# First loads put in the order of their reading, waits moved to the first reader, register loads spread over the tiles

**Profiler page.** How to read it: one execution, slowest core, us unless ns; L and a number is a source line. 1 busy time by engine, 2 the same in 40 slices (tenths; PEclk the granted TensorE clock), 3 DMA queues, 4 the chain that set the end, 5 groups by cost and what they waited for, 6 DMA issues and landing times.

```text
span 551.6 us, 6729 instructions; the slowest of 8 cores (547.2 to 551.6 us)
## 1 busy us (share of the span) xinstructions
PE 493.5 (89%) x2064; PEld 325.6 (59%) x2064; DVE 406.4 (74%) x612; ACT 257.1 (47%) x426; POOL 348.1 (63%) x327
## 2 busy tenths in 40 slices
PE   4877867999999999685999999998999899889796
PEld 3644533655656554234776777776676567657675
DVE  0689997888898988575589868676767588856434
ACT  0342523443525343223455566554455744436896
POOL 3339855999999999920356676868475647465000
PEclk8899988999999999897799999999999999989899
DMA  8801100100101001000000000000000000000001
GB/s 227 266 1 39 38 1 1 39 2 37 39 1 38 1 0 38 3 0 0 0 1 1 1 1 2 1 1 0 2 1 1 0 2 1 1 1 2 0 1 38
DMA packets 3074, 11.42 MB, mean 21 GB/s; under 512 B 416, under 2 KB 1008, under 8 KB 2784
## 3 DMA queue, kind: packets, MB, share of 16 engines
q1 hardware_dynamic: 2448, 9.84, 5.8%
q10 hardware_dynamic: 288, 0.66, 0.4%
q0 software_dynamic: 304, 0.50, 0.4%
HBM read 10.47 MB, written 0.52 MB: 20 GB/s over the span
## 4 chain that ended last, share of the span: by engine, by line
PE 66%; DVE 18%; issue 6%; ACT 4%; POOL 3%; DMA 2%; DVEq 0%; ACTq 0%; POOLq 0%
PE bank L1187 10%; PE bank L1346 8%; PE bank L1348 8%; PE bank L1347 8%; PE bank L1208 6%; PE bank L1377 3%; PE bank L1113 2%; PE bank L1098 2%; DMA shape_c<-in_shape_c 2%; DVE work L1924 2%; DVE work L1916 2%; PE bank L1269 1%; PE bank L1556 1%; DVE work L1628 1%; PE bank L1242 1%
## 5 line engine op out<-in xcount | busy, mean ns | idle before, releaser
L641 POOL TENSOR_TENSOR h_lo<-work,h_hi 128x512 fp32r<-128x512 f32 x81 | 104.4, 1292 | 110.7 <-ACT h_hi L877 99.7
L961 ACT ACTIVATE work<-bank,vec 128x512 f32<-128x512 f32 x81 | 55.7, 688 | 88.8 <-PE bank L1348 88.4
L1916 DVE SCALAR_TENSOR_TENSOR work<-bank,vec,work 128x512 f32<-128x512 f32 x72 | 54.0, 750 | 36.8 <-ACT work L961 27.5
L1346 PE MATMUL bank<-t_hi,w_lo 128*128 128x512 f32 x162 | 79.2, 489 | 0.0
L526 POOL TENSOR_TENSOR work<-work 128x1024 f32<-128x1024 f32 x23 | 61.4, 2689 | 15.9 <-ACT work L709 9.5
L1348 PE MATMUL bank<-t_hi,w_hi 128*128 128x512 f32 x162 | 65.7, 406 | 0.0
L1347 PE MATMUL bank<-t_lo,w_hi 128*128 128x512 f32 x162 | 65.7, 405 | 0.0
L1924 DVE TENSOR_TENSOR work<-work,bank 128x512 f32<-128x512 f32 x72 | 49.4, 687 | 18.6 <-PE bank L1377 14.6
L877 ACT ACTIVATE h_hi<-work 128x512 fp32r<-128x512 f32 x81 | 50.6, 625 | 13.2 <-DVE work L1924 12.0
L526 POOL TENSOR_TENSOR x<-work 128x1024 f32<-128x1024 f32 x26 | 51.7, 1988 | 1.4 <-POOL b_part L550 0.3
L1695 DVE TENSOR_TENSOR work<-bank,work 128x512 f32<-128x512 f32 x36 | 24.2, 688 | 18.4 <-PE bank L1187 11.9
(11 more groups left out here) (328 smaller groups left out, 1086.0 us busy)
## 6 DMA issues: line engine op xcount, KB each, us to landing
xT<-in_keys_x SPq DMA_DIRECT2D x8, 512.0 KB, 3.7
x<-in_token_x SPq DMA_DIRECT2D x1, 1792.0 KB, 22.4
x<-in_w_moe SPq DMA_DIRECT2D x1, 1728.0 KB, 17.1
x<-in_token_x SPq DMA_DIRECT2D x1, 512.0 KB, 9.5
tern_w<-in_tern_w SPq DMA_DIRECT2D x1, 512.0 KB, 3.2
out<-work SPq DMA_DIRECT2D x4, 128.0 KB, 1.8
w_l<-in_w_l SPq DMA_DIRECT2D x1, 458.0 KB, 22.3
shape_c<-in_shape_c ACTq DMA_DIRECT2D x1, 384.0 KB, 11.8
```

Of the source, the lines that this page charges most:

```text
L641: pl.tensor_tensor(h_lo[v % DEEP][:], hid[v % DEEP], h_hi[v % DEEP][:].bitcast(F32), ALU.subtract).then_inc(s("h_lo_done"), 1)
L961: a.activation(silu[v % DEEP], bank[:, v % 2, :], ACT.Silu, bias=vcol("b1", u) if u < PAIRS else vcol("sb1")).then_inc(s("silu_done"), 1)
L1346: mm(to, w_lo[:, blk, :], hi, start=start, stop=False)
L1916: v_.scalar_tensor_tensor(upb[v % DEEP], bank[:, 2 + v % 2, :], vcol("b3", u), silu[v % DEEP], ALU.add, ALU.mult).then_inc(s("up_done"), 1)
```

**Timings so far.**

| what | us |
|---|---|
| time, median of 3 runs (553.64 to 553.83) | 553.68 |
| the profiled execution, its own time | 553.45 |
| its span on the slowest core (cores: 547.2 to 551.6) | 551.6 |
| TensorE busy with products | 493.5 (89% of the span) |
| VectorE busy | 406.4 (74%) |
| GpSimd busy | 348.1 (63%) |
| ScalarE busy | 257.1 (47%) |
| chain that ended last, the load of `shape_c` | 2% of the span |
| chain that ended last, all of TensorE | 66% |

**Computes.**

```python
qkv = x @ W_qkv.T
q = softmax(q, axis=-1) * Hs ** -0.5
k_exp = exp(k - max(k, axis=time))
kv = cumsum(outer(k_exp, v)) / (cumsum(k_exp)[..., None] + 1e-09)
xo = einsum(q, kv)
x = layernorm(x + xo @ W_out.T)
```

**Modification.**

- SyncE issues the keys of sequence 0, then `shape_c` (ScalarE's before), the own tokens and `w_moe`. The foreign tokens, `sel`, `b2` and `w_l1` are issued only behind the keys of sequence 1, which wait for `v_ps` = 2.
- ScalarE issues `w_attn` in two parts (keys and queries; values and output), and then `place`, which was GpSimd's first load.
- GpSimd sets its three constants first, waits for the keys of sequence 0, and then issues four small loads in place of seven.
- TensorE has no products of zeros ahead of the first keys. It waits for `shape_c` at its first turning, and for the second part of `w_attn` at its first values.
- TensorE's eight register loads are spread: one in tile 1, one in each foreign tile. VectorE's one comes behind the first seven operations.

```diff
@@ sync
             sp.dma_start(xT[0][:], io["keys_x"][0]).then_inc(s("x_in"), 16)
+            sp.dma_start(shape_c[:], io["shape_c"]).then_inc(s("const_in"), 16)
             sp.dma_start(x1[:, 0:T], io["token_x"][:, 0:T]).then_inc(s("own_in"), 16)
             sp.dma_start(w_moe, ...
-            sp.dma_start(x1[:, T:], io["token_x"][:, T:]).then_inc(s("foreign_in"), 16)
-            sp.dma_start(w_l1[:], io["w_l1"]).then_inc(s("l1_w_in"), 16)
             for b in range(1, B):
                 sp.wait_ge(s("v_ps"), b + 1)
                 sp.dma_start(xT[0][:], io["keys_x"][b]).then_inc(s("x_in"), 16)
+                if b == 1:
+                    sp.dma_start(x1[:, T:], io["token_x"][:, T:]).then_inc(s("foreign_in"), 16)
+                    sp.dma_start(sel_raw[0:PARTS * KP, :], io["sel"]).then_inc(s("spread_in"), 16)
+                    sp.dma_start(b2_raw[0:PARTS * KP, :], io["b2"]).then_inc(s("spread_in"), 16)
+                    sp.dma_start(w_l1[:], io["w_l1"]).then_inc(s("l1_w_in"), 16)
@@ gpsimd
-            pl.dma_start(place[:], io["place"]).then_inc(s("place_in"), 16)
-            for dst, src in ((rank...), (bias_row...), (vec...), (ssm_w...), (b2_raw...), (sel_raw...)):
-                pl.dma_start(dst, src).then_inc(s("small_in"), 16)
             pl.memset(eps_c[:], EPS).then_inc(s("filled"), 1)
             pl.memset(one_c[:], 1.0).then_inc(s("filled"), 1)
             pl.memset(eps_in[:], EPS_IN).then_inc(s("filled"), 1)
+            pool.wait_ge(s("x_in"), 16)
+            for dst, src in ((rank...), (bias_row...), (vec...), (ssm_w...)):
+                pl.dma_start(dst, src).then_inc(s("small_in"), 16)
@@ scalar
-            act.dma_start(w_attn[:], io["w_attn"]).then_inc(s("attn_w_in"), 16)
-            act.dma_start(shape_c[:], io["shape_c"]).then_inc(s("const_in"), 16)
+            act.dma_start(w_attn[:, 0:2 * P], io["w_attn"][:, 0:2 * P]).then_inc(s("attn_w_in"), 16)
+            act.dma_start(w_attn[:, 2 * P:], io["w_attn"][:, 2 * P:]).then_inc(s("value_w_in"), 16)
+            act.dma_start(place[:], io["place"]).then_inc(s("place_in"), 16)
@@ tensor, values(t)
+                if t == 0:
+                    pe.wait_ge(s("value_w_in"), 16)
@@ tensor, turn_kexp(t)
                 if t == 0:
+                    pe.wait_ge(s("const_in"), 16)
                     pe.wait_ge(s("qsh_done"), 1)
@@ tensor, start
-            keep_clock(7, 0)
             pe.wait_ge(s("attn_w_in"), 16)
-            pe.wait_ge(s("const_in"), 16)
             all_keys(0)
             queries(0)
             keep_clock(3, 0)
-            pe.wait_ge(s("place_in"), 16)
-            first_at = [pe.value_load(...) for j in range(B)]
             values(0)
             turn_kexp(0)
@@ tensor, loop over tiles t and chunks c, g = CH * t + c
+                    if g == CH:
+                        pe.wait_ge(s("place_in"), 16)
+                    if g == CH or c == 0 and t >= NO:
+                        load_place()
@@ vector
             dve.wait_ge(s("filled"), 3)
-            dve.wait_ge(s("place_in"), 16)
-            own_from = dve.value_load(...)
             key_max(0)
             query_shift(0)
             key_sums(0)
             query_sum(0)
             denominator(0)
             query_less(0)
+            dve.wait_ge(s("place_in"), 16)
+            own_from = dve.value_load(...)
             centre_out_weights()
```

More of the change, by code:

```diff
@@ L497, in _ @@
             pl = nc.gpsimd
-            pl.dma_start(place[:], io["place"]).then_inc(s("place_in"), 16)
-            for dst, src in ((rank[:], io["rank"]), (bias_row[:], io["bias_row"]),
-                             (vec[:], io["vec"]), (ssm_w[:], io["ssm_w"]), (b2_raw[0:PARTS * KP, :], io["b2"]),
-                             (sel_raw[0:PARTS * KP, :], io["sel"])):
-                pl.dma_start(dst, src).then_inc(s("small_in"), 16)
             pl.memset(eps_c[:], EPS).then_inc(s("filled"), 1)
@@ L505, in _ @@
             pl.memset(eps_in[:], EPS_IN).then_inc(s("filled"), 1)
+            pool.wait_ge(s("x_in"), 16)
+            for dst, src in ((rank[:], io["rank"]), (bias_row[:], io["bias_row"]), (vec[:], io["vec"]), (ssm_w[:], io["ssm_w"])):
+                pl.dma_start(dst, src).then_inc(s("small_in"), 16)
             steps = [0]
@@ L834, in _ @@
                     weights_high(2)
-                    act.wait_ge(s("small_in"), 16 * 6)
+                    act.wait_ge(s("spread_in"), 16 * 2)
                     a.activation(sel[:].rearrange("p u n -> p (u n)"), sel_raw[0:PARTS * KP, :], ACT.Copy).then_inc(s("sel_done"), 1)
@@ L858, in _ @@
                     act.wait_ge(s("const_in"), 16)
-                    act.wait_ge(s("small_in"), 16 * 6)
+                    act.wait_ge(s("small_in"), 16 * 4)
                     a.activation(cmat_r[:], cmat, ACT.Copy)
@@ L1287, in turn_first_gates, with load_place @@
                         t_.then_inc(s("gateT_ps"), 1)
-            keep_clock(7, 0)
+            first_at = []
+            def load_place():
+                j = len(first_at)
+                first_at.append(pe.value_load(first_of[0:1, j:j + 1].bitcast(I32), min_val=0, max_val=(B - 1) * J))
             pe.wait_ge(s("attn_w_in"), 16)
-            pe.wait_ge(s("const_in"), 16)
             all_keys(0)
@@ L1295, in _ @@
             keep_clock(3, 0)
-            pe.wait_ge(s("place_in"), 16)
-            first_at = [pe.value_load(first_of[0:1, j:j + 1].bitcast(I32), min_val=0, max_val=(B - 1) * J) for j in range(B)]
             values(0)
@@ L1414, in side @@
                 if what == "bias":
-                    pe.wait_ge(s("small_in"), 16 * 6)
+                    pe.wait_ge(s("small_in"), 16 * 4)
                     pe.wait_ge(s("l1_w_in"), 16)
@@ L1711, in centre_out_weights @@
             def centre_out_weights():
-                dve.wait_ge(s("attn_w_in"), 16)
+                dve.wait_ge(s("value_w_in"), 16)
                 link(v_.reduce_sum(wmean[:, 0:1], wout_raw, axis=AX))
@@ L1728, in mean_down_bias @@
                 rows = slice(0, PARTS * KP)
-                dve.wait_ge(s("small_in"), 16 * 6)
+                dve.wait_ge(s("spread_in"), 16 * 2)
                 link(v_.reduce_sum(wmean[rows, 50:51], b2_raw[rows, :], axis=AX))
@@ L1835, in _ @@
             dve.wait_ge(s("filled"), 3)
-            dve.wait_ge(s("place_in"), 16)
-            own_from = dve.value_load(mine[0:1, 0:1].bitcast(I32), min_val=0, max_val=BLOCK - 1)
             key_max(0)
@@ L1843, in _ @@
             query_less(0)
+            dve.wait_ge(s("place_in"), 16)
+            own_from = dve.value_load(mine[0:1, 0:1].bitcast(I32), min_val=0, max_val=BLOCK - 1)
             centre_out_weights()
```

**Predicted.** The prediction took loads to bound the kernel, through TensorE's first keys waiting for the constants. From 553.7 us it took 7.0 for earlier keys and added 0.7 for register loads, giving 547.4; it predicted 547.3 us, range 545.3 to 550.0.

**Outcome.** New time over old: 0.9888, so faster.

The changed kernel took 547.36 us (median of 4 runs, 547.18 to 547.66) against 553.71 us before, measured beside it (4 runs, 553.64 to 553.83). The ratio is 0.9888 (95% interval 0.9872 to 0.9904), 6.35 us less. The cores' spans were 541.3 to 545.5 us, mean 543.4, against 547.2 to 551.6, mean 549.7.

A forecast was written before the change was run, and what follows sets the result against it.

The forecast's parts named there:

- The keys' start bounds the kernel, and its shift reaches the end: TensorE's first keys, at 13.06 us, wait for the constants' load; the 7.0 us gained there should reach the kernel's end.
- First keys at about 6.1 us, 7.0 us gained: At the start, keys' loads come first, about 0.8 MB sharing the engines: tokens in at 5.6 to 6.5 us, instead of 13.06.
- The constants and the later loads are in time: Constants land by 8 us, first turning about 7.7 us behind the keys; later loads have tens of us of room.
- Dropping the products of zeros costs nothing: Ahead of the first keys: behind 6.5 us of idleness they ran at clock 0.50 already, and a cold start is no slower.
- A register load costs at most 0.21 us, eight of them 0.2 to 1.9 us in the loop: Seven or eight register loads in TensorE's busy loop, VectorE's in a chain without idle time: 0.2 to 1.9 us, say 0.7.
- 7.0 - 0.7: The forecast's net gain: 7.0 us from earlier first keys, less 0.7 us for the register loads in their new places.
- The strongest way to a slower kernel: In TensorE's busy stretch, each register load drains its queue, 1 us or more; with VectorE's 8 to 9 us, about 555 us.

**Why the prediction was right in its time, and where its steps were not.**

The main cause of the 6.35 us is that the first keys start 6.3 us earlier on the slowest core (6.76 in place of 13.06 us; 6.6 on the mean of the cores), because they no longer wait for the constants and because their own loads come first, and that everything behind them stayed at its distance: the keys of the second sequence start 6.4 us earlier on the mean, and from there to the end both kernels take 519.6 and 519.7 us. The full gain takes three of the four parts together. With the wait for the constants put back ahead of the keys the kernel took 549.56 us, with the old order of loads 550.32, with TensorE's register loads back in one place 556.0. Alone, in the kernel before, the moved wait brought 1.3 us and the spread register loads nothing (553.42 us). The fourth part, dropping the products of zeros, gives away 2.0 us (1.0 us on the mean of the cores): with them put back the changed kernel took 545.39.

**The keys' start bounds the kernel, and its shift reaches the end.** This held: from the second keys to the end all eight kernels, of which six are variants of these two, took 519.2 to 520.1 us on the mean of the cores.

**First keys at about 6.1 us, 7.0 us gained.** The mechanism was right, the size a little off: 6.76 us on the slowest core, a gain of 6.3. By core the start was 4.9 to 6.8 us; the slices of one core had put the landing at 5.6 to 6.5 and told nothing of that spread. The forecast took 0.8 MB to be moved by then; on the slowest core the slices had moved about 1.05 MB when the first part of the weights landed (an estimate from their rates). Since the time is that of the slowest core, the late cores count.

**The constants and the later loads are in time.** The constants were (they landed at 8.9 us, the first turning started at 14.67). That the later loads have tens of us of room said when they are needed, and not what they hold up. Their new place, behind the keys of the second sequence, is worth about 2 us: with the old order those keys' load took 9.88 us in the queue, TensorE stood for it, and spans were 3.0 us longer where the first keys account for 1.1. In the kernel before, this backlog was hidden because the load came 5 us later.

**Dropping the products of zeros costs nothing.** Against the kernel before this came out, 3.78 us for the first keys against 3.75, and so the sum had no error from it. As a judgement on that part of the change it failed. In the kernel before, 6.5 us of idleness stood between the products of zeros and the keys. The same change takes that idleness away: with the products put back, the keys follow at once and take 1.88 us, and without them 3.78. The forecast named what made them useless and didn't ask whether that was still there afterwards.

**A register load costs at most 0.21 us, eight of them 0.2 to 1.9 us in the loop.** This failed twice, in opposite directions. A load is dearer than 0.21 us, and in the loop it nevertheless costs nothing. The forecast read the 1.66 us between the weight loads of the products of zeros and those of the values as the time in which the register loads ran. The account that fits the runs is another: the sequencer, the part of the engine that reads the program, had handed over the keys, the queries and the products of zeros and read the registers while TensorE worked through 6.9 us of them, from 13.06 on. With the loads together and too little to run behind, eight took 5.5 to 5.6 us from the landing of their tile on all eight cores (5.4 to 5.5 in the kernel with the wait moved alone), 0.69 each. And spread over the loop they cost nothing measurable: 23.77 us a tile with and without, ratio 1.0005 (0.9994 to 1.0015) with the spreading alone. VectorE's, too: from its subtraction to the sum behind it passed 1.91 us before and 1.92 after. The Trainium skill, page "Perfetto Trace Analysis", section "Per-instruction lifecycle: what the profiler-reported window actually captures", has the sequencer push a product into a queue and go on to the next instruction. The traces agree with it, since register loads that take 5.5 us when they stand alone went unseen in the kernel before, in a stretch in which TensorE had no gap.

So 7.0 - 0.7 came to the measured 6.35 by luck in its last digit: the gain was 0.7 us too large (6.3 measured on the slowest core) and the cost 0.7 us too large (nothing measurable), and the two misses cancelled. The sum also had the register loads only as a cost of their new place. What mattered was that they left the old one: the changed kernel with TensorE's eight put back there took 8.6 us longer, 6.8 on the mean of the cores. The strongest way to a slower kernel, register loads of 1 us that drain TensorE in the loop, did not happen; the price of one was not far from it, but it didn't reach TensorE where the change had put them.

**What to carry to other kernels.**

When an early wait goes away, list everything that had its time behind it: register loads, a queue's backlog, another engine's wait. Each may have slack only because of that wait, and the one with the least limits the new gain; here the moved wait alone brought 1.3 of 6.35 us. Judge work that warms an engine by the idle time that will stand behind it after the change, not by the one in the old trace. And time a register load by taking the queued work in front of it away: behind queued products it did not show here.

**What the runs showed of the hardware that was not expected.**

- A register load on TensorE's sequencer from a small tile took 0.69 us (5.5 to 5.6 us for eight, on eight cores), and nothing that showed behind queued products (23.77 us a tile with and without one). The Trainium skill, page "Runtime: NRT & Kernel Launch", section "Instruction fetch mechanics", gives about 200 ns for a register load even in bulk. The loads of this kernel, eight in a row, took over three times that each, and for them the measurement decides.
- A granted clock of 1.00 at the start of a trace does not show the rate. In the changed kernel the window of 6.2 to 10.2 us has 1.00, and the four passes of the first keys took 3.78 us with 0.34 us for a load of weights. In the kernel before, the window of 13 to 17 us has 0.50 and the same four passes took 3.75 with 0.33. Behind the products of zeros they took 1.88 with 0.19. So the first keys of the changed kernel ran at the lower level, 1.2 GHz, and only the lengths of the rows show it.
- Idleness cost more than itself. In the kernel with the register loads together TensorE stood idle for 9.1 us on the slowest core; behind that gap the eight passes of the values took 2.04 us against 1.05, and the granted clock was 0.50 from 16 to 26 us. On that core, and on two in the kernel with the wait moved alone, the values' half rate lasted longest and the products slowed a second time, and the second keys came 14.6 to 14.7 us behind the first values where the other cores of these two kernels needed 11.6 to 12.0.
